# Cross-attention on eight cores: audio projections of both batches first, own buffers for the second batch, layer-norm statistics taken a stage later

## What was changed

TensorE's order becomes: audio of both batches, interleaved by chunk; wv; text of batch 0; text of batch 1; scores of batch 0; transposes, probabilities by context and output of batch 0; the rest of batch 1. The transfers are reordered to match. Batch 1's columns get buffers that are free at the start, and its normed keys get other buffers than those of batch 0. The small tensors are declared behind the large ones. The first weights' row means are taken by ScalarE, with an accumulating copy, where VectorE took them with a reduction. VectorE takes half of the bias additions and all sums of squares over chunks. The spread of batch 0's key deviations stands inside the first text chunk. The residual rows of batch 1 are centred on ScalarE ahead of the output, wv has its row means taken off, so that the output tiles of batch 1 need no mean; the last tile is computed in two halves of 256 columns in two banks, and its two stores go out from two queues. The diff, cut to its core (one half of the loop over the last tile's halves, and the order of ScalarE and of VectorE ahead of the tail, are not shown):

```diff
-    WARM_UP = 11
+    WARM_UP = 10
...
         res_parts = sb("res_parts", [P, H])
+        res_parts_hi, res_parts_lo = sb("res_parts_hi", [P, H], f32r), sb("res_parts_lo", [P, H], f32r)
...
+        cT1_in, xT1_in = probs[:, 0:KD, :], probs
+        res_row, go_row, be_row = res_parts, cT_in[:, 1, :], cT_in[:, 2, :]
+        qT_hi_of = ([qT_hi[:, c, :] for c in range(KH)],) * BATCHES
+        qT_lo_of = ([qT_lo[:, c, :] for c in range(KH)],) * BATCHES
+        kT_hi_of = ([kT_hi[:, c, :] for c in range(KH)], [xT_hi[:, c, :] for c in range(KH)])
+        kT_lo_of = ([kT_lo[:, c, :] for c in range(KH)], [xT_lo[:, c, :] for c in range(KH)])
+        cT1_hi, cT1_lo = qT_hi[:, 0:KD, :], qT_lo[:, 0:KD, :]
+        xT1_hi, xT1_lo = pT_hi, pT_lo
+        q_raw_of = ([q_raw[:, c, :] for c in range(KH)],) * BATCHES
+        k_raw_of = ([k_raw[:, c, :] for c in range(KH)], [cT_in[:, c, :] for c in range(KD)] + [k1_last[:, :]])
...
+        go_psum, be_psum = S[0], S[1]
+        scores_bank = ((R[0], R[1], R[3], R[2]), S)
+        pc_bank = ((R[1], S[1], S[2]), S[0:KD])
...
+            for c in range(KD):
+                sp.dma_start(wa_in[:, c, :], w_audio[c * P:(c + 1) * P, :]).then_inc(s_wa[c], DMA)
+                sp.dma_start(cT_in[:, c, :], ctx_cols[0, :, c * L:(c + 1) * L]).then_inc(s_cT0[c], DMA)
+                sp.dma_start(cT1_in[:, c, :], ctx_cols[1, :, c * L:(c + 1) * L]).then_inc(s_cT1[c], DMA)
+                if c == 0:
+                    sp.dma_start(cols[:, :, :], vectors.rearrange("p (v c) -> p v c", v=6)).then_inc(s_cols, DMA)
             for k in range(KH):
-                sp.dma_start(waT_in[:, k, :], w_audio_t[k * P:(k + 1) * P, :]).then_inc(s_wv_in[k], DMA)
-                sp.dma_start(wo_in[:, k, :], w_out[k * P:(k + 1) * P, :]).then_inc(s_wv_in[k], DMA)
-
...
-
+                sp.dma_start(waT_in[:, k, :], w_audio_t[k * P:(k + 1) * P, :]).then_inc(s_waT_in[k], DMA)
+                sp.dma_start(wo_in[:, k, :], w_out[k * P:(k + 1) * P, :]).then_inc(s_wo_in[k], DMA)
+            for c in range(KH):
+                sp.dma_start(wt_in[:, c, :], w_text[c * P:(c + 1) * P, :]).then_inc(s_wt[c], DMA)
+                sp.dma_start(xT_in[:, c, :], x_cols[0, :, c * L:(c + 1) * L]).then_inc(s_xT0[c], DMA)
+            for c in range(KH):
+                if c < KD:
+                    sp.wait_ge(s_cTlo1, c + 1)
+                sp.dma_start(xT1_in[:, c, :], x_cols[1, :, c * L:(c + 1) * L]).then_inc(s_xT1[c], DMA)
             sp.wait_ge(s_waTlo, KH)
             sp.dma_start(c_in[:, :, :], ctx_rows[0, :, :].rearrange("p (t d) -> p t d", t=T)).then_inc(s_c_in[0], DMA)
-            sp.wait_ge(s_xTlo, 2 * KH)
+            sp.wait_ge(s_resplo, 1)
+            sp.dma_start(res_row[:, :], b_out.rearrange("(a h) -> a h", a=1).partition_broadcast(P)).then_inc(s_b_row, DMA)
+            sp.dma_start(y0[:, :, :], x_rows[0, :, :].rearrange("p (t h) -> p t h", t=T)).then_inc(s_x_in[0], DMA)
+            sp.wait_ge(s_xTlo, KH)
             sp.dma_start(y_of[1][:, :, :], x_rows[1, :, :].rearrange("p (t h) -> p t h", t=T)).then_inc(s_x_in[1], DMA)
+            sp.wait_ge(audio.lo_made, done(1, KH, KD - 1))
...
+            project_audio(0, 0)
+            project_audio(1, 0, range(KH - 1))
+            project_audio(0, 1, between=biases_summed_first)
             pe.wait_ge(s_bmean, 1)
-            project_as_cut(audio, s_cThi, s_cTlo, s_wahi, s_walo)
-            pe.wait_ge(text.biased, KD)
-            wv_chunk(0)
+            project_audio(1, 0, (KH - 1,))
+            project_audio(1, 1)
+            project_audio(0, 2)
+            project_audio(1, 2)
+            wv_product(0)
+            wv_product(1)
+            sum_squares(audio, 0)
+            wv_product(2)
+            wv_product(3)
+            pe.wait_ge(s_ident, 1)
+
+            def spread_second(n):
+                if n == 1:
+                    spread(audio, 0)
+
+            project_text0(0, between=spread_second)
+            for k in range(1, KH):
+                project_text0(k)
+            project_text1(0, lo_last=True)
+            project_text1(1, range(KH - 1))
             sum_squares(text, 0)
-            wv_chunk(1)
-            wv_chunk(2, (0,))
-            pe.wait_ge(s_ident, 1)
+            project_text1(1, (KH - 1,))
+            project_text1(2, range(KH - 1))
             spread(text, 0)
-            wv_chunk(2, range(1, KD))
-            wv_chunk(3)
-            sum_squares(audio, 0)
-            for c in range(KH):
-
...
+            project_text1(2, (KH - 1,))
+            project_text1(3)
+            sum_squares(audio, 1)
             scores(0, 0)
-            scores(0, 1)
-            sum_squares(text, 1)
-            scores(0, 2)
+            spread(audio, 1)
+            for t in range(1, T):
+                scores(0, t)
+            for t in range(T - 1):
+                transpose_probs0(t)
+            residual_row()
+            sum_squares(text, 1, (0, 1))
+            transpose_probs0(T - 1)
+            sum_squares(text, 1, (2, 3))
+            probs_ctx0_lo_last()
             spread(text, 1)
-            scores(0, 3)
-            for c in range(KH):
-
...
-                if c == 1:
-                    transpose_probs(0)
-            probs_ctx(0, 0)
-            probs_ctx(0, 1, (0,))
-            pe.wait_ge(s_plo, T)
-            sum_squares(audio, 1)
-            probs_ctx(0, 1, (1, 2, 3))
-            spread(audio, 1)
+            probs_ctx(0, 1)
             probs_ctx(0, 2)
 
-            def first_outputs(b):
-
-                for t in (0, 1):
-                    output(b, t, range(KD - 1))
-                for t in (0, 1):
-                    output(b, t, (KD - 1,))
-
-            first_outputs(0)
+            for t in (0, 1):
+                output(0, t, range(KD - 1))
+            for t in (0, 1):
+                output(0, t, (KD - 1,))
             for t in range(T):
                 scores(1, t)
             output(0, 2)
-            transpose_probs(1)
+            transpose_probs1()
             output(0, 3)
             for i in range(KD):
                 probs_ctx(1, i)
-            first_outputs(1)
-            output(1, 2)
-            output(1, 3)
+            for t in range(T - 1):
+                output(1, t)
+            pe.wait_ge(s_y, done(0, T, T - 1))
+            pe.wait_ge(s_plo, done(1, T, T - 1))
+            for half, psum in ((LEFT, R[3]), (RIGHT, S[3])):
...
+            def first_audio_hi(c):
+
+                act.wait_ge(s_wa[c], DMA)
+                nc.scalar.activation(wa_hi[:, c, :], wa_in[:, c, :], ACT.Copy, scale=-1.0 / H,
+                                     accum_out=w_mean[:, c:c + 1]).then_inc(s_wamean, 1)
+                act.wait_ge(s_wamean, c + 1)
+                nc.scalar.activation(wa_hi[:, c, :], wa_in[:, c, :], ACT.Identity,
+                                     bias=w_mean[:, c:c + 1]).then_inc(s_wahi, 1)
+                if c > 0:
+                    act.wait_ge(s_cT0[c], DMA)
+                    cut(cT_hi[:, c, :], cT_in[:, c, :], s_cThi)
+                act.wait_ge(s_cT1[c], DMA)
+                cut(cT1_hi[:, c, :], cT1_in[:, c, :], s_cThi1)
...
+            def residual_sum1(t):
+                act.wait_ge(s_xres, done(1, T, t))
+                nc.scalar.activation(y_squares[:, t, :], y_of[1][:, t, :], ACT.Copy,
+                                     accum_out=y_sum[:, t:t + 1]).then_inc(s_ysum1, 1)
+
+            def minus_means1():
+                act.wait_ge(s_ysum1, T)
+                nc.scalar.activation(y_minus_mean[:, :], y_sum[:, :], ACT.Copy, scale=-1.0 / H).then_inc(s_ymean1, 1)
+
+            def centre_residual1(t):
+                act.wait_ge(s_ymean1, 1)
+                nc.scalar.activation(y_of[1][:, t, :], y_of[1][:, t, :], ACT.Identity,
+                                     bias=y_minus_mean[:, t:t + 1]).then_inc(s_xcent, 1)
...
+            def wv_minus_means():
+                for i in range(KD):
+                    act.wait_ge(s_wvmm, i + 1)
+                    nc.scalar.activation(wv_hi[:, i, :], S[i][:, :], ACT.Copy, scale=-1.0 / H,
+                                         accum_out=wv_mean[:, i:i + 1]).then_inc(s_wvmean, 1)
+
+            def wv_centred_hi(i):
+                act.wait_ge(s_wvmean, i + 1)
+                nc.scalar.activation(wv_hi[:, i, :], S[i][:, :], ACT.Identity,
+                                     bias=wv_mean[:, i:i + 1]).then_inc(s_wvhi, 1)
...
+            def output_rows_last(n, half, psum):
+
+                t, y = T - 1, y_of[1]
+                dve.wait_ge(s_omm_last, n + 1)
+                nc.vector.scalar_tensor_tensor(out=y[:, t, half], in0=psum[:, 0:H // 2], scalar=p_inv[:, 1, t:t + 1],
+                                               in1=y[:, t, half], op0=ALU.mult, op1=ALU.add).then_inc(s_y_last, 1)
+
+            def scale_last(n, half):
+                dve.wait_ge(s_y_last, n + 1)
```

(276 more changed lines are left out.)

555 lines of the change are left out of this document (238 added, 317 removed).

## The program it belongs to

```python
text_p = einsum('bld,dh->blh', H_l, W_text) + b_text      # H_l (16, 512, 512)
audio_p = einsum('bsd,dh->bsh', H_a, W_audio) + b_audio   # H_a (16, 512, 384)
Q = layer_norm(text_p, g1, beta1)
K = layer_norm(audio_p, g2, beta2)
V = audio_p
alpha = softmax(einsum('blh,bsh->bls', Q, K) / sqrt(512), axis=-1)
H_hyper = einsum('blh,hk->blk', einsum('bls,bsh->blh', alpha, V), W_out) + b_out
return layer_norm(H_hyper + H_l, g_out, beta_out)         # H_l is x, H_a is ctx_768
```

## Baseline

| | before |
|---|---|
| time, three runs | 133.91, 134.10 and 147.03 us, median 134.1 us |
| span of the profiled execution | 131.6 us (its core 1, the slowest) |
| TensorE (PE) busy | 118.4 us, 90% |
| VectorE (DVE) busy | 92.8 us, 70% |
| ScalarE (ACT) busy | 73.8 us, 56% |
| GpSimd (POOL) busy | 58.9 us, 45% |
| chain that ended last | PE 82%, DMA 5%, POOL 4%, ACT 3%, DVE 1% |
| PE waiting in total | 3.4 us for the first weight chunk on ACT, 1.0 us for the ones |

### One profiled run, no edit

One profiled execution on the slowest core, in us unless ns is written; L12 is line 12 of the kernel. 1 busy time (PEld: TensorE's weight loads), 2 busy tenths in 40 slices (PEclk: granted clock), 3 DMA queues, 4 the chain that ended last, 5 costly groups with the idle time before them and its releaser, 6 DMA issues.

```text
span 131.6 us, 1619 instructions; the slowest of 8 cores (129.7 to 131.6 us)
## 1 busy us (share of the span) xinstructions
PE 118.4 (90%) x550; PEld 98.6 (75%) x550; DVE 92.8 (70%) x160; ACT 73.8 (56%) x140; POOL 58.9 (45%) x56
## 2 busy tenths in 40 slices
PE   6819999999999999999999999999999999999200
PEld 6717888888888788888889888888888888888100
DVE  0239868999999999992856722899952792238881
ACT  4054625998798799905259951690083704508710
POOL 2000000030868231699940335969449103942980
PEclk9999999999999999999999999999999999999975
DMA  3899999206999360001500000000002200030034
GB/s 110 128 377 361 280 319 334 87 0 211 357 177 291 57 271 5 0 0 19 220 0 0 5 0 0 0 0 2 0 5 80 80 0 0 20 139 0 34 126 159
DMA packets 5911, 14.00 MB, mean 106 GB/s; under 512 B 784, under 2 KB 1552, under 8 KB 5520
## 3 DMA queue, kind: packets, MB, share of 16 engines
q1 hardware_dynamic: 5904, 13.91, 34.0%
HBM read 11.81 MB, written 2.10 MB: 106 GB/s over the span
## 4 chain that ended last, share of the span: by engine, by line
PE 82%; DMA 5%; POOL 4%; ACT 3%; DVE 1%; POOLq 1%; issue 0%; DVEq 0%; SPq 0%
PE bank L236 57%; PE bank L258 16%; DMA xT_in<-in_x_cols 5%; PE bank L326 3%; PE bank L291 2%; POOL y_rstd L922 2%; POOL xT_in L928 2%; PE bank L299 1%; ACT k_squares L496 1%; PE bank L278 1%; POOLq L45 1%; PE bank L274 1%; PE bank L275 1%; DVE xT_in L713 1%; ACT xT_hi L430 0%; ACT wt_hi L437 0%
## 5 line engine op out<-in xcount | busy, mean ns | idle before, releaser
L886 POOL TENSOR_TENSOR q_squares<-q_squares 128x512 f32<-128x512 f32 x3 | 4.7, 1577 | 29.7 <-ACT q_squares L447 29.7
L466 ACT ACTIVATE probs<-bank,s_bias 128x512 f32<-128x512 f32 x8 | 5.5, 687 | 17.4 <-DVE s_bias L663 17.4
L236 PE MATMUL bank<-pT_hi,c_hi 128*128 128x512 f32 x36 | 14.4, 401 | 0.0
L236 PE MATMUL bank<-pT_hi,c_lo 128*128 128x512 f32 x36 | 14.1, 391 | 0.0
L236 PE MATMUL bank<-pT_lo,c_hi 128*128 128x512 f32 x36 | 14.0, 390 | 0.0
L236 PE MATMUL bank<-kT_hi,qT_hi 128*128 128x512 f32 x32 | 12.6, 395 | 0.0
L236 PE MATMUL bank<-kT_hi,qT_lo 128*128 128x512 f32 x32 | 12.5, 390 | 0.0
L236 PE MATMUL bank<-kT_lo,qT_hi 128*128 128x512 f32 x32 | 12.5, 390 | 0.0
L896 POOL TENSOR_TENSOR c_lo<-c_in,c_hi 128x384 fp32r<-128x384 f32 x8 | 10.1, 1286 | 1.3 <-ACT c_hi L430 1.3
L886 POOL TENSOR_TENSOR k_squares<-k_squares 128x512 f32<-128x512 f32 x3 | 3.9, 1299 | 13.1 <-ACT k_squares L447 13.1
L661 DVE TENSOR_REDUCE s_max<-bank 128x1 f32<-128x512 f32 x8 | 5.5, 686 | 5.9 <-PE bank L236 5.9
(11 more groups left out here) (136 smaller groups left out, 335.9 us busy)
## 6 DMA issues: line engine op xcount, KB each, us to landing
c_in<-in_ctx_rows SPq DMA_DIRECT2D x2, 768.0 KB, 6.6
q_raw<-in_w_text SPq DMA_DIRECT2D x4, 256.0 KB, 6.9
xT_in<-in_x_cols SPq DMA_DIRECT2D x4, 256.0 KB, 7.1
probs<-in_w_out SPq DMA_DIRECT2D x4, 256.0 KB, 9.2
xT_in<-in_x_cols SPq DMA_DIRECT2D x1, 1024.0 KB, 9.1
y<-in_x_rows SPq DMA_DIRECT2D x1, 1024.0 KB, 9.3
xT_in<-in_x_rows SPq DMA_DIRECT2D x1, 1024.0 KB, 5.0
out_rows<-y SPq DMA_DIRECT2D x4, 256.0 KB, 2.5
```

Of the source, the lines that this page charges most:

```text
L236: last = nc.tensor.matmul(psum, l, r, start=(k == 0 and n == 0), stop=(k == chunks - 1 and n == 2))
L466: nc.scalar.activation(probs[:, t, :], S[t][:, :], ACT.Exp, scale=SCALE, bias=s_bias[:, t:t + 1], accum_out=p_sum[:, t:t + 1]).then_inc(s_ ...
L886: nc.gpsimd.tensor_tensor(side.squares[:, 0, :], side.squares[:, 0, :], side.squares[:, c, :], ALU.add).then_inc(side.added, 1)
```

## Expected

TensorE was taken to bound the kernel from first projection to last output. 134.1 - 2.2 (head) - 2.6 (tail) + 1.5 (new waits) = 130.8 us, range 127.6 to 134.0.

## Timing with the edit

Slower: a run takes 5.9% more time than it did.

The changed kernel took 141.88 us (141.06 to 142.34 in four executions) where the kernel before took 134.47 us (133.91, 134.10, 134.84 and 147.03 us): 1.059 times as long, interval 1.051 to 1.067. The ratio leaves out the 147.03 us and the two executions of the changed kernel in which one pair of cores kept the full clock. A second measurement gave 141.94 us and 1.062 (1.056 to 1.068).

A forecast was written before the change was run, and what follows sets the result against it.

The forecast's parts named there:

- TensorE's rate: From first projection to last output, a 512-column matmul every 12.89 / 56 = 0.230 us, never waiting once fed.
- The head: First 28 matmuls, 8.72 us where 6.4 us would do: interleaving both batches' audio should give back about 2.2 us.
- The waits in the middle: Ahead of batch 0's scores, for normed queries, and at its softmax without a covering projection: 1.5 us of waits.
- The tail: After TensorE's end, 8.9 us: less GpSimd queueing, no last-tile mean and additions in halves save 2.6 us.
- The rival: Between text projections and context product, TensorE waits three or four times for VectorE and ScalarE, 6 us; time 135.3 us.

## Afterwards

### Why the prediction was wrong

**The main cause.** The prediction took TensorE's rate, 0.230 us a matmul, from the kernel before and carried it over. That step failed. In the changed kernel the granted clock drops from 1.00 to 0.81 between 10 and 13 us and stays there, and a matmul takes 0.2625 us instead of 0.2267 us. The kernel has large matmuls worth 444 of 512 columns (the last tile's nine are eighteen of 256): 444 x 0.0358 = 15.9 us. The counterpart agrees: the same kernel with an unused buffer and semaphore declared, and not one instruction more (the twin, from here on), stayed at the full clock, took 126.31 us, and its TensorE needed 112.6 us for what took 128.1 us in the changed kernel, 15.5 us less. Within single executions of the changed kernel, too, pairs of cores at 0.99 to 1.00 were done after 122.8 to 125.4 us and those at 0.82 after 138.3 to 139.5 us. So the change made the kernel about 8 us shorter by its work, and the clock took some 15.5 us: 134 - 8 + 15.5 = 141.5 us, measured 141.9.

**What makes the clock fall is not settled.** The new order of work does not suffice: it ran at the full clock without warm-up (128.06 us) and in the twin. Nor does a beginning without a gap on all cores: the kernel before with a warm-up of 26 matmuls kept 0.97 or more in nine of ten executions. Nor is it a low clock of that chip alone: beside the changed kernel the kernel before kept 0.956 or more in eleven executions. Nor is it fixed by the program alone: with 11 warm-up matmuls three of 16 pairs of cores fell, on a chip where the twin lost none of 16, and the kernel before, which lost none there either, lost a pair in four of 23 executions on another chip. In the changed kernel 38 of 40 pairs fell, over ten executions. But no altered version was tried on the chip where the changed kernel was timed a second time, nor, as far as is known, the changed kernel on theirs (the chip of its first measurement is not on record). So whether the shifted addresses and numbers or the chip kept the clock up stays open.

The Trainium skill, "TensorE: Matmul & The Clock Gate", section "Seeing it yourself", tells of a peak-current limiter that takes a whole die to 13/16 of the clock, 1.95 GHz, when three or more of its cores run dense matmuls, and holds it while the load lasts. The level and the holding agree with the trace: 0.81 until the end, and 512 columns in 0.2625 us are 1.95 columns a ns. The rest does not: the kernel before was busy for 24.00 of 24.00 us at 1.00 with all eight cores at work, and it was pairs of cores, not dies, that fell.

**The head: right in direction, too small, and for a wrong reason.** The first 28 matmuls of the kernel before took 8.72 us where the full rate gives 6.4 us, and I put the 2.2 us down to operands that are cut too slowly, which interleaving the audio of both batches would mend. The trace of that core shows no wait behind the first matmul. The first ten start 0.43 us apart (the first two 0.56 us), half the full rate, right after 3.4 us of idleness; cores 2 and 7, which idled 3.4 and 3.1 us, are as slow and have a granted clock of 0.50 there. With the warm-up of the kernel before lengthened to 26 matmuls, so that the idleness goes and the cutting stays as it was, the first matmuls follow at 0.23 to 0.25 us, and the kernel took 132.55 us against 133.88 us. It was the half clock behind a pause. In the twin the pause is nearly gone: TensorE begins at 5.4 us (5.0 to 6.2 us over the cores) where the slowest core before began at 9.4, 4.0 us earlier. Five other cores before began at 6.5 to 6.8 us, but they waited 2.3 to 3.2 us in all for operands of the projections. I had left the start at 9.4 us. From the first projection to the last output the twin's TensorE needs only 0.7 us less (112.6 against 113.3 us), though the half clock of some 2 us is gone; 0.9 us of that went into new waits, and what took the rest stays open.

**The waits in the middle: too large.** I forecast 1.5 us of new waits between the text projections and the softmax of batch 0, above all for the normed queries. There is none for them in the twin, though a rest of the queries takes VectorE 1.13 us and not the 0.78 us of my sum. The one wait there is 0.6 us, for the sum of squares of the queries; the changed kernel at the low clock has none.

**The tail: right.** I forecast 2.6 us less behind the last output. From TensorE's end to the end of the span it was 8.9 us before, 5.9 us in the twin, 3.0 us less; GpSimd's queue on the chain went from 1.13 to 0.60 us. In the changed kernel at the low clock it was 6.7 us, 2.2 us less. Head, way and tail together, 4.0 + 0.7 + 3.0 us, are the 7.7 us between the spans of 131.6 and 123.9 us. So against a forecast gain of 3.3 us (134.1 - 130.8) the work gained about 8 us at the full clock, and the low clock turned it into a loss.

**The rival was the wrong one.** The case written down against me, 135.3 us by waits for VectorE and ScalarE, had the right direction and a wrong cause: TensorE waits less than before. A change of the clock was in neither case, though one of the four executions of the kernel before, at 147.03 us, stood 12 us or more above the others before anything was predicted (its clocks are not on record).

### What to carry to other kernels

Look at the granted clock of every core before anything else: where TensorE has no waits, the clock is the time, and a better order can lose to it (15.5 us here against 8 us won). A change of a few per cent in a kernel that keeps TensorE full on all cores is not judged by one version of the program on one chip: a twin that differs in nothing but an unused declaration shows what the work costs and what the clock does, and only with both on the same chip does it tell the program's part from the chip's. Pauses put in to keep the clock up cost more than the wait: with 5.3 us of waiting in the middle the kernel took 6.4 us longer than the twin (on another chip), and with 7.1 us of waiting near the end 10.1 us longer than the same kernel without the pause, since the clock was at 0.50 behind them. Where the first matmuls are slow, look at how far apart they start before blaming the operands: 0.43 us instead of 0.23 us, with no wait in the view, was the half clock.

### What the runs showed of the hardware that I had not expected

- In every execution on record the two cores of a pair (0 and 1, 2 and 3, and so on) fall together, and the other pair of the same die can stay at 0.99.
- At a granted clock of 0.81 (0.8125 in the trace's record) a matmul of 512 columns takes 1.158 times as long as at 1.00, not 1 / 0.8125 = 1.23 times: 0.2267 us at 1.00 is more than 512 columns at 2.4 GHz (0.213 us), 0.2625 us is just 512 columns at 0.8125 of it.
- A fallen clock may hide waits: the wait of 0.6 us for VectorE is there at the full clock and not at 0.81.
- Without any warm-up the changed kernel took 128.06 us, 1.8 us more than the twin with ten warm-up matmuls on another chip, its first 25 projection matmuls taking 8.52 us. After 5.5 us of idleness the first twelve start 0.43 to 0.46 us apart, half the full rate, on a core whose rows all show a granted clock of 1.00: the view of the clock can miss the half clock, the spacing of the matmuls does not.
